# A vision-transformer layer on one core: image strips loaded piece by piece, expert weights loaded in later steps

## The chip, the cores and the metric

The kernel runs on one core of a Trainium2 chip. The metric is the device time of one execution in microseconds (us). Three runs of the kernel before gave a median of 1055.86 us (1052.46 to 1057.45).

## The reference, cut to what matters

64 images of 3 x 224 x 224 (float32) are cut into 14 x 14 patches of 16 x 16 and embedded in 128 features. The attention of one layer and a mixture-of-experts MLP follow:

```python
h = patches(x) @ tok_w.T + tok_b                   # (64, 196, 128)
h = h + attention(layernorm(h), Wq, Wkv, Wo)       # 8 heads of 64; h is taken as (S=64, B=196, D)
h = h + experts(layernorm(h), router_w, W1, b1, W2, b2)  # 6 experts of 341, gate from the mean over places
```

The attention runs over the 64 images at each of the 196 places, under a causal mask. The router mixes up to 6 experts per image with weights from a fixed table. The gate needs the mean over all 196 places, so the MLP can only begin when the attention of every place is done.

## The kernel before, in words

**Two phases.** Phase one embeds the patches and runs the attention; phase two (from about 750 us) is the MLP, over pairs of images. The change touches phase one only.

**Steps of phase one.** A tile holds one place (a row of the patch grid on each half of the partitions, two rows at a time, so a tile is 2 places x 64 images). A duo is two tiles; there are 49 duos, and `steps` walks the software pipeline from n = -3 to 50. Everything is unrolled. In step n each engine works on several duos at once: TensorE computes the scores of duo n (L840, 64 matmuls of 64x64), mixes the values of duo n-1 (L863, 64 matmuls of 64x64), values of n (L827 to L829), output projection of n-1 (L876), embedding of n+2 (L767, L780), keys and queries of n+1 (L729 to L731), and turns the probabilities (L850). VectorE masks, sums and normalises, and at the end of its step n copies patches of duo n+3 out of `xbuf` into `patch` (`pack`, L1074); each copy raises the semaphore `packed` by 1, four for each duo.

**The x buffer.** `xbuf` has two halves. One strip of the images (two rows of patches) is 7 duos, 14 tiles; half 0 holds the seven places on the left, half 1 the seven on the right. Tiles 0 to 6 of a strip come from half 0, tiles 7 to 13 from half 1. Each half is loaded by `load_x` in six DMAs (2 rows of patches x 3 channels) of 448 KB each, in packets of 448 bytes. The half of the next strip may be written when the last tile of this strip's half is packed: that is within duo 7r+3 for half 0 and at the end of duo 7r+6 for half 1.

**The queue of SyncE (SP)** issues nearly all DMAs, in program order. At the start: half 0 of the first strip, four attention weights, half 1, then, after a wait on `zeroed`, all thirteen DMAs of the expert weights (`mlp_w_in`; 1024 KB of W1 in two, 896 KB of W2 in two, nine small ones). After that, in each step n: `save_h1(n-1)` waits for `h1_done` (L1118 on VectorE) and stores the duo's result in two DMAs of 64 KB; and in two of each seven steps a whole half of x is issued in one go: half 0 in step n with n+3 = 7r+3, after a wait on `packed`, half 1 in step n with n+2 = 7r+6:

```python
                if a.k % HALF_W == HALF_W // 2 and more(a):
                    sp.wait_ge(packed, a.count(4, 2))
                    load_x(sp, next_strip(a), 0)
                if b.k % HALF_W == HALF_W - 1 and more(b):
                    sp.wait_ge(packed, b.count(4, 4))
                    load_x(sp, next_strip(b), 1)
```

The data of half 0 is first read in VectorE's step n+4, that of half 1 likewise four steps after its issue. ScalarE takes the expert weights (`mlp_w_in`) after step 46. The stored `h1` buffers are used again two steps later (`h1_saved`).

The functions that the diff touches:

Of the kernel before, what the change touches and what calls it, by code (L numbers as in the profile page):

```python
# [28 lines left out]
IMAGES, CHANNELS, SIDE, PATCH = 64, 3, 224, 16  # L29
GRID = SIDE // PATCH  # L30
# [9 lines left out]
HALF_ROWS = FEW * FF  # L40
HT = -(-HALF_ROWS // P)
# [10 lines left out]
HALF_W = GRID // 2  # L52
# [52 lines left out]
def steps(eng, step):  # L105


    for n in range(-3, DUOS + 2):
        step(Duo(0, n))
# [24 lines left out]
def pairs(eng, pair):  # L134


    for k in range(PEELED):
        pair(Pair(0, k))
    turns = (IPAIRS - PEELED - 1) // PAIR_BODY
    with eng.Fori(0, turns) as turn:  # L140
        for k in range(PEELED, PEELED + PAIR_BODY):
            pair(Pair(turn, k))
    for k in range(PEELED + turns * PAIR_BODY, IPAIRS):
        pair(Pair(0, k))


def build(nc, x, tok_w, tok_b, wq, wkv, wo, router_w, w1, b1, w2, b2, part_w, out):
    h1_dram = nc.dram_tensor("h1_dram", (IMAGES, PLACES, D), F32, kind="Internal").ap()
    ctx = ExitStack()
    with ctx:  # L150
        def sb(name, shape, dt=F32, at=ctx):
            return at.enter_context(nc.sbuf_tensor(name, shape, dt))

        def sem(name):
            return ctx.enter_context(nc.semaphore(name))
# [8 lines left out]
        b2_sb = sb("b2_sb", [EXPERTS, D])  # L164
        router_sb = sb("router_sb", [PARTS, D])
        routerT = sb("routerT", [P, PARTS])
        part_sb = sb("part_sb", [PARTS, EXPERTS])
# [9 lines left out]
        xbuf = sb("xbuf", [P, 2, CHANNELS * PATCH, HALF_W * PATCH], at=one)  # L177
# [78 lines left out]
        tw_in, bias_in, attn_w_in, mlp_w_in = sem("tw_in"), sem("bias_in"), sem("attn_w_in"), sem("mlp_w_in")  # L256
        x_in = [sem("x_in0"), sem("x_in1")]
# [3 lines left out]
        packed = sem("packed")  # L261
# [30 lines left out]

        block = ctx.enter_context(nc.Block())

        def load_x(eng, r, half):


            for a in range(2):
                src = x[:, :, bass.ds((2 * r + a) * PATCH, PATCH), half * HALF_W * PATCH:(half + 1) * HALF_W * PATCH]
                for c in range(CHANNELS):  # L300
                    eng.dma_start(xbuf[a * IMAGES:(a + 1) * IMAGES, half, c * PATCH:(c + 1) * PATCH, :],
                                  src[:, c, :, :]).then_inc(x_in[half], 16)
        X_DMAS = 2 * CHANNELS * 16
        MLP_DMAS = 13

# [42 lines left out]
        @block.sync  # L348
        def _(sp):
            load_x(sp, 0, 0)  # L350
            for dst, src in ((wq_raw, wq), (wk_raw, wkv[0:HEADS * DH, :]), (wv_raw, wkv[HEADS * DH:2 * HEADS * DH, :])):
                sp.dma_start(dst[:, :, :], src.rearrange("(t p) j -> p t j", p=P)).then_inc(attn_w_in, 16)
            sp.dma_start(wo_raw[:, :], wo).then_inc(attn_w_in, 16)
            load_x(sp, 0, 1)

            sp.wait_ge(zeroed, 5)
            full = (HT - 1) * P
            rest = HALF_ROWS - full
            w2_rows = w2.rearrange("e f d -> (e f) d")
            b1_flat = b1.rearrange("e f -> (e f)")  # L360
            for half in range(2):
                first, tile = half * HALF_ROWS, half * HT
                sp.dma_start(w1_raw[:, half, 0:HALF_ROWS].rearrange("p (e f) -> p e f", e=FEW),
                             w1[half * FEW:(half + 1) * FEW, :, :].rearrange("e d f -> d e f")).then_inc(mlp_w_in, 16)
                sp.dma_start(w2_raw[:, tile:tile + HT - 1, :],
                             w2_rows[first:first + full, :].rearrange("(t p) d -> p t d", p=P)).then_inc(mlp_w_in, 16)
                sp.dma_start(w2_raw[0:rest, tile + HT - 1, :], w2_rows[first + full:first + HALF_ROWS, :]).then_inc(mlp_w_in, 16)
                sp.dma_start(b1_rows[tile:tile + HT - 1, :],
                             b1_flat[first:first + full].rearrange("(t p) -> t p", p=P)).then_inc(mlp_w_in, 16)
                sp.dma_start(b1_rows[tile + HT - 1:tile + HT, 0:rest],  # L370
                             b1_flat[first + full:first + HALF_ROWS].rearrange("(o p) -> o p", o=1)).then_inc(mlp_w_in, 16)
            sp.dma_start(b2_sb[:, :], b2).then_inc(mlp_w_in, 16)
            sp.dma_start(router_sb[:, :], router_w).then_inc(mlp_w_in, 16)
            sp.dma_start(part_sb[:, :], part_w).then_inc(mlp_w_in, 16)


            def save_h1(m):

                sp.wait_ge(h1_done, m.count(2, 2))
                for a in range(2):  # L380
                    place = m.turn * (2 * GRID) + ((m.k // HALF_W * 2 + a) * GRID + m.k % HALF_W * 2)
                    sp.dma_start(h1_dram[:, bass.ds(place, 2), :],
                                 h1[a * IMAGES:(a + 1) * IMAGES, m.k % 2, :, :]).then_inc(h1_saved[m.k % 2], 16)

            def next_strip(m):
                return m.turn + (m.k // HALF_W + 1)

            def more(m):
                return m.looped() or m.real() and m.k // HALF_W + 1 < GRID // 2

            def step(n):
                if n.plus(-1).real():
                    save_h1(n.plus(-1))
                a, b = n.plus(3), n.plus(2)
                if a.k % HALF_W == HALF_W // 2 and more(a):

                    sp.wait_ge(packed, a.count(4, 2))
                    load_x(sp, next_strip(a), 0)
                if b.k % HALF_W == HALF_W - 1 and more(b):
                    sp.wait_ge(packed, b.count(4, 4))  # L400
                    load_x(sp, next_strip(b), 1)

            steps(sp, step)
            for k in range(2):
                sp.wait_ge(h1_saved[k], 32 * ((DUOS + 1 - k) // 2))

            def load_h1(j):
                if j.number() not in (0, 1):
                    sp.wait_ge(o_done, j.count(1, -1))
                for b in range(2):  # L410
                    img = j.count(2, b)
                    sp.dma_start(h1_in[:, j.k % 2, 2 * b:2 * b + 2, :],
                                 h1_dram[bass.ds(img, 1), :, :].rearrange("o (p a) d -> (o p) a d", a=2)
                                 ).then_inc(h1_loaded[j.k % 2], 16)

            def save(j):
                sp.wait_ge(o_done, j.count(1, 1))
                for b in range(2):
                    img = j.count(2, b)
                    sp.dma_start(out[bass.ds(img, 1), :, :].rearrange("o (p a) d -> (o p) a d", a=2),  # L420
                                 o_sb[:, j.k % 2, 2 * b:2 * b + 2, :]).then_inc(o_saved[j.k % 2], 16)

            def pair(j):
                load_h1(j)
                if not j.first():
                    save(j.plus(-1))
                if j.last():
                    save(j)
            pairs(sp, pair)
            for k in range(2):  # L430
                sp.wait_ge(o_saved[k], 32 * IPAIRS // 2)
# [958 lines left out]
```

## Time and profile before

| | |
|---|---|
| median of three runs | 1055.86 us (1052.46 to 1057.45) |
| profiled execution | 1058.13 us, of which the program's span is 1056.3 us |
| TensorE matmul busy | 1003.6 us, 95% of the span |
| TensorE weight loads busy | 942.1 us (89%) |
| VectorE, ScalarE, GpSimd busy | 717.6, 708.1, 227.2 us |
| mean granted TensorE clock | 0.979 of full speed |
| moved by DMA | 63.33 MB; x in 84 DMAs of 448 KB |

The busy time of TensorE is a sum over a pipelined engine with modelled ends, so the 95% is read as "TensorE sets the pace", not as "TensorE is at its peak". What it loses is seen in its idle gaps and in the length of its steps. "issue" as the releaser of a gap means that the engine waited for nothing that the profile shows as a semaphore. Packets of the kind "instruction" in the DMA views are the engines' own program text being fetched.

### The profile page before, as it was taken

The page shows a single profiled execution, that of the slowest core. Times are in us where ns is not written, and L with a number is a line of the kernel's source. Part 1 is how long each engine was busy: PE and PEld are TensorE (multiplying, and loading weights), DVE is VectorE, ACT ScalarE, POOL GpSimd, SP SyncE. Part 2 cuts the span into 40 slices and gives each one's busy share as a digit, 9 for nine tenths or more (in the row PEclk, how much of TensorE's full clock was granted, in tenths as well). Part 3 has the DMA queues.
Part 4 walks back from the last instruction along what each step waited for, and adds up shares of the span by engine and source line. Part 5 has one row for each costly group of instructions (what it writes and reads, how often), then busy time and mean ns, then how long its engine had stood idle before and what let it go on. Part 6 is the DMA issues. An engine that isn't in the chain of part 4 may idle for free.

```text
span 1056.3 us, 32848 instructions
## 1 busy us (share of the span) xinstructions
PE 1003.6 (95%) x12553; PEld 942.1 (89%) x12553; DVE 717.6 (68%) x2226; ACT 708.1 (67%) x1525; POOL 227.2 (22%) x255
## 2 busy tenths in 40 slices
PE   7899999999999998999999989997799999999998
PEld 4789899999899998989989989986699999999997
DVE  1566566666666665666666767775588888888887
ACT  1556666667567665667665656664488888888885
POOL 2133232333332232333222333223000000000000
PEclk9999999999999999999999999997699999999999
DMA  9961634347070707070734240000011111111111
GB/s 183 179 102 29 95 58 71 61 68 114 14 110 20 111 13 115 13 116 13 114 61 65 50 79 12 13 11 12 17 38 40 47 46 46 46 42 37 43 46 49
DMA packets 114656, 63.33 MB, mean 60 GB/s; under 512 B 90939, under 2 KB 114264, under 8 KB 114520
## 3 DMA queue, kind: packets, MB, share of 16 engines
q1 hardware_dynamic: 114232, 60.98, 32.0%
q8 instruction: 95, 1.56, 0.7%
q10 hardware_dynamic: 288, 0.46, 0.2%
q14 instruction: 41, 0.34, 0.1%
HBM read 48.58 MB, written 12.85 MB: 58 GB/s over the span
## 4 chain that ended last, share of the span: by engine, by line
PE 92%; issue 2%; DVE 2%; DMA 1%; ACT 1%; SPq 1%; POOL 0%; DVEq 0%; ACTq 0%
PE bank L780 12%; PE bank L729 10%; PE bank L731 10%; PE bank L730 10%; PE bank L876 9%; PE bank L767 6%; PE s_ps L840 5%; PE bank L863 5%; PE bank L850 4%; PE bank L985 4%; PE bank L827 3%; PE s_ps L731 2%; PE s_ps L729 2%; PE s_ps L730 2%; PE bank L829 2%
## 5 line engine op out<-in xcount | busy, mean ns | idle before, releaser
L481 POOL TENSOR_TENSOR sm<-sm,smax 128x512 f32<-128x512 f32 x98 | 100.3, 1044 | 406.5 <-DVE smax L1104 406.5
L680 ACT ACTIVATE g<-bank,b_col 128x392 f32<-128x392 f32 x256 | 150.7, 589 | 54.2 <-PE bank L731 44.1
L780 PE MATMUL bank<-twT,xT 128*128 128x128 f32 x1176 | 143.4, 279 | 3.6 <-issue 2.3
L1287 DVE TENSOR_TENSOR g_lo<-g,g_hi 128x392 fp32r<-128x392 f32 x192 | 108.4, 565 | 55.2 <-ACT g_hi L688 52.4
L780 PEld LDWEIGHTS bank<-twT,xT 128*128 128x128 f32 x1176 | 138.6, 196 | 6.8 <-issue 5.2
L609 ACT ACTIVATE pT<-bank 128x512 f32<-128x512 f32 x98 | 58.4, 596 | 126.6 <-PE bank L850 126.6
L488 POOL TENSOR_TENSOR pe_<-pe_,sinv 128x512 f32<-128x512 f32 x98 | 100.3, 1045 | 111.5 <-DVE sinv L1110 111.5
L587 ACT ACTIVATE qk<-bank 128x512 f32<-128x512 f32 x196 | 113.3, 594 | 14.4 <-PE bank L731 3.6
L729 PE MATMUL bank<-zT_hi,qk_hi 128*128 128x256 f32 x392 | 115.4, 294 | 0.9 <-DVE zT_lo L1145 0.9
L731 PE MATMUL bank<-zT_lo,qk_hi 128*128 128x256 f32 x392 | 111.5, 284 | 0.0
L730 PE MATMUL bank<-zT_hi,qk_lo 128*128 128x256 f32 x392 | 111.3, 284 | 0.0
L729 PE MATMUL bank<-zp_hi,w_hi 128*128 128x392 f32 x256 | 109.5, 428 | 0.0
L563 ACT ACTIVATE xT<-bank 128x384 f32<-128x384 f32 x196 | 85.6, 495 | 29.8 <-PE bank L767 28.7
L1118 DVE TENSOR_TENSOR h<-bank,h 128x128 f32<-128x128 f32 x98 | 23.9, 287 | 119.6 <-PE bank L876 119.6
L578 ACT ACTIVATE oT<-bank 128x512 f32<-128x512 f32 x98 | 53.3, 595 | 75.4 <-PE bank L863 75.4
L876 PE MATMUL bank<-woT,oT 128*128 128x128 f32 x784 | 98.1, 279 | 3.5 <-issue 2.8
L876 PEld LDWEIGHTS bank<-woT,oT 128*128 128x128 f32 x784 | 93.8, 196 | 3.8 <-issue 2.9
L731 PE MATMUL bank<-zp_lo,w_hi 128*128 128x392 f32 x256 | 88.5, 346 | 0.0
L730 PE MATMUL bank<-zp_hi,w_lo 128*128 128x392 f32 x256 | 87.8, 343 | 0.0
L1097 DVE TENSOR_TENSOR sm<-s_ps,mask 128x512 f32<-128x512 f32 x98 | 63.0, 684 | 35.0 <-PE s_ps L840 35.0
L767 PE MATMUL bank<-ident,patch 128*128 128x128 f32 x588 | 80.0, 273 | 2.2 <-DVE patch L1074 2.2
L729 PEld LDWEIGHTS bank<-zT_hi,qk_hi 128*128 128x128 f32 x392 | 75.6, 193 | 1.6 <-DVE zT_lo L1145 1.2
(154 smaller groups left out, 2296.0 us busy)
## 6 DMA issues: line engine op xcount, KB each, us to landing
xbuf<-in_x SPq DMA_DIRECT2D x84, 448.0 KB, 10.3
h_dram<-h SPq DMA_DIRECT2D x98, 64.0 KB, 2.1
h_in<-h_dram SPq DMA_DIRECT2D x64, 98.0 KB
out<-o_sb SPq DMA_DIRECT2D x64, 98.0 KB
w_raw<-in_L_ffn_W SPq DMA_DIRECT2D x2, 511.5 KB
w_raw<-in_L_ffn_W SPq DMA_DIRECT2D x2, 448.0 KB
tw_raw<-in_L_tok_w ACTq DMA_DIRECT2D x1, 384.0 KB, 3.7
wq_raw<-in_L_attn_Wq SPq DMA_DIRECT2D x1, 256.0 KB, 8.7
```

What stands on the lines that cost most here:

```text
L481: pool.tensor_tensor(sm[:, e, :, :], sm[:, e, :, :], smax[:, e, :].unsqueeze(2).to_broadcast([P, HEADS, IMAGES]), ALU.subtract).then_inc(s ...
L488: pool.tensor_tensor(pe_[:, e, :, :], pe_[:, e, :, :], sinv[:, e, :].unsqueeze(2).to_broadcast([P, HEADS, IMAGES]), ALU.mult).then_inc(p_r ...
L563: act.activation(xT[:, e, 3 * h:3 * h + 3, :], xT_ps[e][h][:, 0:3 * P].rearrange("p (k t) -> p k t", t=P), ACT.Copy).then_inc(xT_done, 1)
L587: act.activation(qk[:, i % 2, t:t + 2, :, :, :].rearrange("p t a e k -> p t (a e k)"), kq_ps[i][:, :].rearrange("p (t x) -> p t x", x=2 * ...
L680: act.activation(g[:, ring(j, s, halves, 4), :], bank[ring(j, s, halves, 3)][:, 0:PT], ACT.Gelu, bias=b1_col[:, t:t + 1]).then_inc(gelu_do ...
L729: pe.matmul(o, a_hi, b_hi, start=start, stop=False)
L730: pe.matmul(o, a_lo, b_hi, start=False, stop=False)
L731: return pe.matmul(o, a_hi, b_lo, start=False, stop=stop)
L767: mm = pe.transpose(xT_ps[e][h][:, k * P:(k + 1) * P], patch[:, e, row:row + ROWS8, :].rearrange("p r c -> p (r c)"), ident[:, :])
L780: mm = pe.matmul(h_ps[:, e * D:(e + 1) * D], xT[:, e, k, :], twT[:, k, :], start=(k == 0), stop=(k == KT - 1))
L876: mm = pe.matmul(y_ps[:, e * D:(e + 1) * D], oT[:, e, t, :], woT[:, t, :], start=(t == 0), stop=(t == PAIRS - 1))
L1287: dve.tensor_tensor(g_lo[:, b, :], g[:, b, :], g_hi[:, b, :].bitcast(F32), ALU.subtract).then_inc(g_ready, 1)
```

## The change

`load_x` is now a loop over six calls of `load_piece`, each one DMA of 448 KB; the first strip is loaded as before. The later strips are issued one piece at a time. With K = 7r+3 (half 0) or 7r+6 (half 1): piece 0 goes out in step K-3, pieces 1 and 2 in step K-2, pieces 3 and 4 in step K-1, piece 5 in step K. The odd pieces are issued right behind `save_h1`, the even ones behind a wait for `packed` of duo n+3, which now stands in every step. The expert weights go out in steps 3 and 10 (W1, 512 KB each), 6 and 13 (W2, 448 KB each), 17 and 20 (the rest rows and b1) and 24 (three small ones), behind the odd piece.

```diff
+        def load_piece(eng, r, half, piece):
+            a, c = piece // CHANNELS, piece % CHANNELS
+            src = x[:, :, bass.ds((2 * r + a) * PATCH, PATCH), half * HALF_W * PATCH:(half + 1) * HALF_W * PATCH]
+            eng.dma_start(xbuf[a * IMAGES:(a + 1) * IMAGES, half, c * PATCH:(c + 1) * PATCH, :],
+                          src[:, c, :, :]).then_inc(x_in[half], 16)
+
         def load_x(eng, r, half):
-            for a in range(2):
...
+            for piece in range(2 * CHANNELS):
+                load_piece(eng, r, half, piece)
...
-            for half in range(2):
-                first, tile = half * HALF_ROWS, half * HT
+            def load_w1(half):
...
+            def load_mlp(k):
+                if k in (3, 10):
+                    load_w1(k // 10)
+                elif k in (6, 13):
+                    load_w2(k // 10)
+                elif k in (17, 20):
+                    load_rest(k // 20)
+                elif k == 24:
+                    load_small()
...
+            def load_for(m, piece):
+                half = {HALF_W // 2: 0, HALF_W - 1: 1}.get(m.k % HALF_W)
+                if half is not None and more(m):
+                    load_piece(sp, m.k // HALF_W + 1, half, piece)
 
             def step(n):
                 if n.plus(-1).real():
                     save_h1(n.plus(-1))
-                a, b = n.plus(3), n.plus(2)
-                if a.k % HALF_W == HALF_W // 2 and more(a):
-
-                    sp.wait_ge(packed, a.count(4, 2))
-                    load_x(sp, next_strip(a), 0)
-                if b.k % HALF_W == HALF_W - 1 and more(b):
-                    sp.wait_ge(packed, b.count(4, 4))
-                    load_x(sp, next_strip(b), 1)
+                a = n.plus(3)
+                load_for(n.plus(2), 1)
+                load_for(n.plus(1), 3)
+                load_for(n, 5)
+                load_mlp(n.k)
+                if n.real() and a.real():
+                    sp.wait_ge(packed, a.count(4, 4))
+                load_for(a, 0)
+                load_for(n.plus(2), 2)
+                load_for(n.plus(1), 4)
```

## Rows read from the trace of the kernel before

**Rows 1.** The page: TensorE's busy time, and the 40 slices.

```profile
PE 1003.6 (95%) x12553; PEld 942.1 (89%) x12553; DVE 717.6 (68%) x2226; ACT 708.1 (67%) x1525; POOL 227.2 (22%) x255
PE   7899999999999998999999989997799999999998
PEclk9999999999999999999999999997699999999999
DMA  9961634347070707070734240000011111111111
```

**Rows 2.** Waits of TensorE, 51 to 678 us: total us, times, longest.

```profile
PE bank L863 <- issue: 10.2, 7, 4.0
PE s_ps L790 <- issue: 2.8, 1, 2.8
PE bank L876 <- issue: 2.8, 1, 2.8
PE bank L780 <- issue: 2.3, 2, 1.3
PE s_ps L799 <- issue: 2.0, 1, 2.0
PE bank L829 <- issue: 0.7, 1, 0.7
```

**Rows 3.** Timeline of TensorE where a step begins: start, us, instructions.

```profile
51.25 0.56 PE L840 MATMUL s_ps<-qk 64*64 64x64 f32 x22
...
423.00 1.16 PE L840 MATMUL s_ps<-qk 64*64 64x64 f32 x64
423.98 1.11 PE L863 MATMUL bank<-pT,v 64*64 64x64 f32 x64
425.03 0.50 PE L827 MATMUL bank<-wv_hi,zT_hi 128*128 128x512 f32 x1
...
436.57 0.85 PE L840 MATMUL s_ps<-qk 64*64 64x64 f32 x41
...
678.06 0.75 PE L840 MATMUL s_ps<-qk 64*64 64x64 f32 x36
```

**Rows 4.** Busy time by stretch: a disturbed step, then an undisturbed one.

```profile
403.60:423.00 19.40, 15.38 (x223) 14.38 (x223) 9.11 (x34) 9.26 (x23) 4.09 (x4) 0.91 0.70 105
423.00:436.60 13.60, 13.60 (x227) 13.05 (x226) 9.15 (x34) 9.35 (x23) 4.09 (x4) 1.00 0.06 13
```

**Rows 5.** Timeline of TensorE: where it resumes after a wait.

```profile
156.14 0.39 PE L863 MATMUL bank<-pT,v 64*64 64x64 f32 x10 [1.35 <-issue]
...
352.29 0.39 PE L829 MATMUL bank<-wv_hi,zT_lo 128*128 128x512 f32 x1 [0.70 <-issue]
...
409.58 0.35 PE L863 MATMUL bank<-pT,v 64*64 64x64 f32 x9 [4.02 <-issue]
...
613.27 0.44 PE L790 MATMUL s_ps<-ident,z 128*128 128x128 f32 x2 [2.80 <-issue]
```

**Rows 6.** DMA, 51 to 678 us: queues (packets, MB, share).

```profile
q1 hardware_dynamic: 81880, 38.79, 38.5%
q8 instruction: 78, 1.28, 0.9%
```

**Rows 7.** Busy time, 51.2 to 678.1 us.

```profile
51.20:678.10 626.90, 606.11 (x9772) 578.64 (x9770) 406.93 (x1415) 408.55 (x924) 180.07 (x176) 0.99 0.40 64
```

**Rows 8.** Timeline of SP's issues: start, us spent issuing.

```profile
33.16 2.40 SPq L363 DMA_DIRECT2D w_raw<-in_L_ffn_W  x1
...
150.37 10.47 SPq L301 DMA_DIRECT2D xbuf<-in_x  x6
...
397.42 11.06 SPq L301 DMA_DIRECT2D xbuf<-in_x  x6
...
429.24 1.11 SPq L382 DMA_DIRECT2D h_dram<-h  x2
```

**Rows 9.** The line of the x loads; the DMA's rate, 401 to 413 us.

```profile
L301 SPq DMA_DIRECT2D xbuf<-in_x x84: 601/2144/3897, 0.8 to 608.0; - x84
DMA to landing us min/median/max: 5.1/10.3/12.3
DMA packets 4761, 2.12 MB, mean 176 GB/s; under 512 B 4760, under 2 KB 4760, under 8 KB 4760
```

**Rows 10.** DMA, 397.0 to 402.4 us: rate in 40 equal slices.

```profile
GB/s 0 0 30 167 212 76 0 61 197 190 38 0 0 30 86 103 73 123 189 219 256 315 335 342 265 216 183 183 159 173 173 173 169 173 176 183 166 179 169 176
```

**Rows 11.** Timeline of VectorE: the patch copies of the undisturbed step.

```profile
433.49 1.13 DVE L1074 COPY patch<-xbuf 128x384 f32<-128x384 f32 x4
```

More of the change, by code:

```diff
@@ L293, in build @@
         block = ctx.enter_context(nc.Block())
-        def load_x(eng, r, half):
-            for a in range(2):
[L299 to L302, printed above, removed]
+        def load_piece(eng, r, half, piece):
[3 more added lines that the diff above has]
+                          src[:, c, :, :]).then_inc(x_in[half], 16)
+        def load_x(eng, r, half):
+            for piece in range(2 * CHANNELS):
+                load_piece(eng, r, half, piece)
         X_DMAS = 2 * CHANNELS * 16
@@ L360, in _, with load_w2, load_rest @@
             b1_flat = b1.rearrange("e f -> (e f)")
-            for half in range(2):
-                first, tile = half * HALF_ROWS, half * HT
+            def load_w1(half):
                 sp.dma_start(w1_raw[:, half, 0:HALF_ROWS].rearrange("p (e f) -> p e f", e=FEW),
                              w1[half * FEW:(half + 1) * FEW, :, :].rearrange("e d f -> d e f")).then_inc(mlp_w_in, 16)
+            def load_w2(half):
+                first, tile = half * HALF_ROWS, half * HT
                 sp.dma_start(w2_raw[:, tile:tile + HT - 1, :],
                              w2_rows[first:first + full, :].rearrange("(t p) d -> p t d", p=P)).then_inc(mlp_w_in, 16)
+            def load_rest(half):
+                first, tile = half * HALF_ROWS, half * HT
                 sp.dma_start(w2_raw[0:rest, tile + HT - 1, :], w2_rows[first + full:first + HALF_ROWS, :]).then_inc(mlp_w_in, 16)
@@ L371, in _, with load_small @@
                              b1_flat[first + full:first + HALF_ROWS].rearrange("(o p) -> o p", o=1)).then_inc(mlp_w_in, 16)
-            sp.dma_start(b2_sb[:, :], b2).then_inc(mlp_w_in, 16)
-            sp.dma_start(router_sb[:, :], router_w).then_inc(mlp_w_in, 16)
-            sp.dma_start(part_sb[:, :], part_w).then_inc(mlp_w_in, 16)
+            def load_small():
+                sp.dma_start(b2_sb[:, :], b2).then_inc(mlp_w_in, 16)
+                sp.dma_start(router_sb[:, :], router_w).then_inc(mlp_w_in, 16)
+                sp.dma_start(part_sb[:, :], part_w).then_inc(mlp_w_in, 16)
+            def load_mlp(k):
[7 more added lines that the diff above has]
+                    load_small()
             def save_h1(m):
@@ L383, in save_h1 @@
                                  h1[a * IMAGES:(a + 1) * IMAGES, m.k % 2, :, :]).then_inc(h1_saved[m.k % 2], 16)
-            def next_strip(m):
-                return m.turn + (m.k // HALF_W + 1)
             def more(m):
-                return m.looped() or m.real() and m.k // HALF_W + 1 < GRID // 2
+                return m.real() and m.k // HALF_W + 1 < GRID // 2
+            def load_for(m, piece):
+                half = {HALF_W // 2: 0, HALF_W - 1: 1}.get(m.k % HALF_W)
+                if half is not None and more(m):
+                    load_piece(sp, m.k // HALF_W + 1, half, piece)
             def step(n):
```

## The prediction

> **What bounds the kernel.** I read the page first: TensorE is busy 95% of the span, and phase one (the first 27 slices) shows nines nearly throughout [rows 1]. The DMA row alternates between 0 and 7 there, which is the two bursts of x in every seven steps. So TensorE sets the pace, and the change can only gain what TensorE loses to those transfers. Three views size that.
>
> First, the timeline. An undisturbed step lasts 436.57 - 423.00 = 13.57 us. From the start of step 1 to the start of step 45, 44 steps take 678.06 - 51.25 = 626.8 us [rows 3], where 44 x 13.57 = 597.1 would do. The excess is **29.7 us**, 2.8% of the time, and it is the ceiling of what can be gained.
>
> Second, the waits. In this stretch TensorE waits for nothing but "issue", 20.8 us in 13 waits [rows 2]. Three of the four longest are followed by a drop of the granted clock: the step from 403.6 us has 0.91 of full speed on average, the next one 1.00 [rows 4], that is a spell at 1.2 instead of 2.4 GHz: 0.09 x 19.4 = 1.7 us lost. Three such spells (5 us) and some 0.3 us of slower work around each wait (4 us) make up the other 9 us.
>
> Third, what the "issue" waits are. Queue 8 carries 78 instruction packets, 16.4 KB each, in the stretch [rows 6], while TensorE runs 9772 matmuls and 9770 loads [rows 7]: one packet for each 251 of them, about 256 with its semaphore instructions. Counting every TensorE record, the eleven waits over 0.4 us all stand a whole number of 256 records apart. So each is a block of TensorE's own instructions that came too late, and nearly all lie in or just behind a burst: a burst of six pieces starts at 397.42, and TensorE stands 4.02 us until 409.58 [rows 5, 8]. The same DMA engines carry both, and they are full (176 GB/s) while the burst lasts [rows 9].
>
> **How much slack a block has.** I estimate that a block is asked for one block (256 records) ahead of its use; undisturbed packets begin within about a microsecond of that point. The slack is how long TensorE takes for those 256 records, and it depends on where they lie in the step of some 455. The 128 small matmuls of L840 and L863 with their 128 loads pass in 425.03 - 423.00 = 2.0 us [rows 3]; elsewhere 256 records take up to 12 us. Nine steps are 4095 records, sixteen blocks 4096, so the pattern repeats each nine steps: two blocks of sixteen have a slack of 2.7 to 3.2 us, two of 4.0 to 4.6, two of 5.6 to 5.9, the rest over 6.5. Undisturbed, a block needs about 2.8 us from request to resumption (the tightest just fit, two of them lose 0.3 us). The tight ones are asked for at the very end of a step or at the start of the next (steps 3/4, 7/8, 12/13, 16/17, 21/22, 25/26, 30/31, 34/35, 39/40, 43/44). Four of these met a burst before and gave the waits of 1.35, 0.70, 4.02 and 2.80 us [rows 5]; the other seven are at roomier blocks (4.0 to 7.2 us), which met the middle or end of a burst and were delayed by 3 to 6 us.
>
> **The change, part by part.**
> *Removed: the bursts.* A burst queues pieces faster than they move: a lone issue costs 0.6 us, the median in a burst 2.1 and the longest 3.9, and landing takes from 5.1 us (the first) to 12.3 (the last) [rows 9]. With one piece (448 KB = 459 kB; at 176 GB/s 2.6 us) a block can be delayed by 2.6 us and a little, not by 3 to 6. Every block with a slack over 5.5 us then fits: 2.8 + 2.6 = 5.4. Of the 29.7 us, the waits of these and of the 4.0 to 4.6 blocks go nearly whole.
>
> *Added: a piece at the worst moment.* The odd piece goes out behind the save, at 429.24 + 1.11 = 7.4 us into the step [rows 8]; its data, with 128 kB of the save, is through by about 12.2 us (1.4 us from the issue at 397.42 until the rate climbs at 398.9 [rows 8, 10], then 0.7 + 2.6). It is out of the way. The even piece waits for the four patch copies, which end 434.62 - 423.00 = **11.6 us** into the step [rows 11]. Its data runs from 13.0 us to 2.1 us into the next step, over the window in which the tight blocks are asked for: those of steps 7, 16, 25 at 12.4 us (0.8 us behind the issue) and those of 3/4, 12/13, 21/22, 30/31, 39/40 at 0.1 us of the next step (2.1 us behind it). The two at 34/35 and 43/44 meet no even piece. Eight tight blocks instead of four meet x.
>
> *Price of one meeting.* Lower bound: nothing, since a tight block just fits undisturbed and may slip in between packets. Upper bound: what is left of the piece, 2.6 us, or all of it. The nearest rows are the two that met the start of a burst: 1.35 us (asked 1.3 us behind the issue at 150.37) and 0.70 us (2.5 us behind another) [rows 5, 8]. I take 0.6 us of waiting for the first three, 1.3 us for the other four, and 0.3 us of slower work with each: 3 x 0.9 + 4 x 1.6 = 9.1 us. The block of step 3/4 also finds W1's 512 KB ahead of it (3 us more at the same rate): 2.4 us, 0.3, and 1.7 us for the slow clock, 4.4 us. The blocks of slack 4.0 to 4.6 lose perhaps 1 us in all, and some 3 us of the present excess has no tie to x (late blocks of other engines, the 0.3 us above). Sum left: 9.1 + 4.4 + 1 + 3 = **17.5 us** of 29.7, a gain of **12.2 us**.
>
> *Expert weights.* Their issue at the start costs SP 33.2 to 49.4 us, all behind work that nobody waits for; TensorE's waits before 51 us are for the first x and for VectorE and ScalarE. Gone from there: nothing gained. The two waits at 60 and 68 us are behind this backlog and the first burst; they are in the 29.7. In steps 6, 10, 13, 17, 20 and 24 the weights go out at 8 us into the step, and no tight block is asked for before they are through (6 and 13 have no even piece). They are wanted after step 46.
>
> *The wait for `packed` in each step.* It stands in SP's queue ahead of the next `save_h1`, but is met 11.6 us into the step, and the save's own wait is met 6.2 us into the next. SP's W1 issue (0.4 to 2.4 us [rows 8]) ends by 10.5 us. Cost: nothing.
>
> *Later arrival of x.* Piece 5 is issued 7.4 us into step K and lands 5 us later; VectorE reads the half 10.5 us into step K+1. The margin is about 11 us, 8 with W1 behind it. Cost: nothing.
>
> **Sum.** 1058.1 - 12.2 = 1045.9 for the profiled execution; that one was 2.3 us above the median, so 1043.7, rounded to **1044 us**.
>
> **A rule weighed against the rows.** The Trainium skill, DMA: Bandwidth & Descriptors, section Queues, rings and completion order, says that each DMA engine goes round its queues packet by packet and may drain up to 64 descriptors of one before it turns to the next. By it a lone piece delays a block as much as a burst does, since 64 packets of 448 bytes are one piece's share of an engine. The bursts' delays of over 5 us speak for more than this rule's one turn, so the sum does not use it; it is the slower rival's mechanism.
>
> **Rivals.**
> *A. The stalls all but vanish.* If a block that meets a lone piece slips in between its packets, only the 3 us without a tie to x and about 1 us stay: 1055.9 - 25.7 = 1030 us. For it: only 0.70 us at 352.29, with three pieces already issued. Against: 1.35 us at 156.14. Chance 0.2.
> *B. The stalls move.* Mean cost of the eight meetings 2.5 to 3.6 us: 24 to 33 us left, 1050 to 1059 us. Chance 0.13.
> *C. Slower.* Each of the eight meetings is delayed by the whole drain of 2.6 us. The wait is then 2.8 + 2.6 - 2.9 = 2.5 us, like the waits after which the clock fell, so 2.5 + 0.3 + 1.7 = 4.5 us each, 36 us for eight; 1.7 us for each of four blocks of slack 4.4; 3 us for W1 and 3 without a tie to x: 49 us, 19 us more than now, 1075 us. It decides from 3.3 us for each of the eight. For it: 2.80 and 4.02 us of waiting at tight blocks in bursts; against: those had four pieces or more queued. Chance 0.12.
> *D. "issue" has another cause, and the change does nothing:* 1056 us. The Trainium skill, Runtime: NRT & Kernel Launch, section Instruction fetch mechanics, calls the crossing of a 16 KB block mostly hidden. Against it: the 256-record spacing and the place of the waits. Chance 0.03.
> The forecast has 0.52 (1036 to 1050).
>
> **Range and chances.** The low end takes in most of A, the high end B and the nearer part of C: 1029 to 1061 us. Half a percent (5.3 us) is about what a measurement can tell from no change. Faster by more (under 1050.6): the forecast, A and a little of B, 0.75. Same: most of B, and D, 0.15. Slower: C less its edge, 0.10.
>
> **What would show it.** Right: "issue" waits of TensorE at 7/8 to 39/40 in the places named, 0.3 to 2 us each, none at blocks with over 5.5 us of slack; the even pieces issued 11.6 us into a step; pieces landing 4 to 5 us after issue; steps between at 13.57 us; no wait for `xbuf`. Wrong: waits of 2.5 us with a fallen clock at each tight block (C), none (A), or unchanged ones away from the pieces (D); a wait of VectorE's patch copy for x.

## The result: 25.7 us faster, and the profile after

| | before | changed |
|---|---|---|
| median | 1055.41 us (1052.46 to 1057.45, 4 runs) | 1029.74 us (1029.32 to 1030.68, 4 runs) |
| ratio | | 0.976, interval 0.9735 to 0.9785 |
| profiled execution, its span | 1058.13, 1056.3 us | 1029.91, 1028.1 us |

The direction was forecast and the time lies just inside the range (1029 to 1061), but the gain is twice the 12.2 us that the sum gave. Rival A, "the stalls all but vanish" (1030 us, chance 0.2), is what happened.

The page of the changed kernel answers to [rows 1]. The DMA row no longer alternates, and TensorE's row is nines from the third slice to the end of phase one.

```profile
PE 995.9 (97%) x12553; PEld 935.8 (91%) x12553; DVE 718.4 (70%) x2226; ACT 708.4 (69%) x1525; POOL 226.9 (22%) x255
PE   8899999999999999999999999984999999999998
PEclk9999999999999999999999999996799999999999
DMA  9634323443342334233323330001011111111111
```

The waits of TensorE in the changed kernel from 51 to 655 us answer to [rows 2]: one line, 1.3 us, where there were 20.8.

```profile
PE bank L889 <- issue: 1.3, 4, 0.6
```

The first matmul of step 1 and of step 45, as in [rows 3] (L866 is L840 of before), and the same stretch by its busy times, as in [rows 7]. The steps take 651.34 - 51.14 = 600.2 us, 26.6 us less than before and 3.1 us over 44 x 13.57 us. The matmuls and loads are the same to within a few records, and so are queue 8's 78 instruction packets (the last line; [rows 6]): what went is waiting alone.

```profile
51.14 0.46 PE L866 MATMUL s_ps<-qk 64*64 64x64 f32 x16
...
651.34 0.34 PE L866 MATMUL s_ps<-qk 64*64 64x64 f32 x8
```

```profile
51.10:651.30 600.20, 598.82 (x9768) 573.30 (x9766) 407.20 (x1414) 408.99 (x923) 179.89 (x176) 1.00 0.34 71
```

```profile
q8 instruction: 78, 1.28, 1.0%
```

The rest of the 28.2 us between the spans is 1.5 us in step 47 (13.92 us before, 12.43 now). Before, the granted clock fell at 714 us, within that step, behind a wait for the probabilities which both kernels have. In the changed kernel it fell at 699 us, one step later. Which of the two happens is not the change's doing: in `x_only`, described below, the pieces go out at the same times, it fell at 684 us, again within step 47 (13.88 us), and that kernel is as fast.

The line of the x loads, as in [rows 9], shows lone pieces: the median issue takes 0.65 us instead of 2.1, and a piece lands 5.0 us after its issue instead of 10.3.

```profile
L300 SPq DMA_DIRECT2D xbuf<-in_x x84: 595/652/3802, 0.8 to 603.8; - x84
DMA to landing us min/median/max: 4.6/5.0/11.3
```

### The profile page after: what moved, and what is told of

Its sections match the earlier page's. It is cut to its first block, busy times and chain, and to the rows that moved or that the text cites. A ratio compares the mean times of both kernels' runs of the same rounds, so it can differ in the third digit from the quotient of the medians.

```text
span 1028.1 us, 32859 instructions
## 1 busy us (share of the span) xinstructions
PE 995.9 (97%) x12553; PEld 935.8 (91%) x12553; DVE 718.4 (70%) x2226; ACT 708.4 (69%) x1525; POOL 226.9 (22%) x255
## 4 chain that ended last, share of the span: by engine, by line
PE 95%; DVE 2%; ACT 1%; issue 1%; POOL 0%; DMA 0%; DVEq 0%; ACTq 0%
PE bank L806 12%; PE bank L755 10%; PE bank L757 10%; PE bank L756 10%; PE bank L902 9%; PE bank L793 6%; PE s_ps L866 5%; PE bank L889 5%; PE bank L876 4%; PE bank L1011 4%; PE bank L853 3%; PE s_ps L757 2%; PE s_ps L755 2%; PE s_ps L756 2%; PE bank L854 2%; PE bank L855 2%
## 5 line engine op out<-in xcount | busy, mean ns | idle before, releaser
L806 PE MATMUL bank<-twT,xT 128*128 128x128 f32 x1176 | 140.0, 275 | 1.4 <-ACT xT L589 1.3
L806 PEld LDWEIGHTS bank<-twT,xT 128*128 128x128 f32 x1176 | 135.4, 192 | 2.3 <-ACT xT L589 1.5
L546 POOL COPY ewp<-ewall 128x12 f32 (+1 forms) x32 | 14.2, 445 | 291.7 <-DVE y L1339 271.0
```

The lines of the kernel that those rows point to most:

```text
L806: mm = pe.matmul(h_ps[:, e * D:(e + 1) * D], xT[:, e, k, :], twT[:, k, :], start=(k == 0), stop=(k == KT - 1))
```

## The experiments

Ten kernels, in four groups. "Step" times are counted from the first matmul of a step's scores. A **tight block** is one of the eight 256-record blocks of TensorE's instructions with 2.7 to 3.2 us of slack that meet x pieces, as in the prediction. Ratios are to the kernel before, measured beside them.

### Which half of the change does it: `x_only` and `weights_only`

```diff
 # x_only: pieces as in the changed kernel, weights at the start
-                load_mlp(n.k)
...
+            for k in (3, 6, 17, 10, 13, 20, 24):
+                load_mlp(k)
             steps(sp, step)
```

> x in pieces as in the changed kernel, but all expert weights at the start as before. If the bursts of x are the whole cause: 1029 to 1032 us, at most one wait near 60 us left over from the backlog of the weights. If the backlog of the weights at the start mattered: 1033 us or more, with TensorE's issue waits at 60 and 68 us back.

Measured: 1029.15 us (1028.84 to 1030.56), ratio 0.9749 (0.9718 to 0.978). No issue wait of TensorE over 0.15 us is left between 51 and 680 us, and the 44 steps are 1.3 us over 44 x 13.57 us.

```diff
 # weights_only: in step(n), bursts as before, weights in later steps
+                load_mlp(n.k)
+                a, b = n.plus(3), n.plus(2)
+                if a.k % HALF_W == HALF_W // 2 and more(a):
+                    sp.wait_ge(packed, a.count(4, 2))
+                    load_x(sp, a.k // HALF_W + 1, 0)
...
```

> Expert weights spread as in the changed kernel, x in bursts of six as before. Bursts are the cause: 1052 to 1056 us (at most the two waits at 60 and 68 us, 2.9 us in all, may go), issue waits of TensorE around 20 us. If spreading the weights is what helps: under 1045 us.

Measured: 1057.18 us (1050.82 to 1061.64), ratio 1.0006 (0.9983 to 1.0029). The waits of TensorE, 51 to 690 us, sum to 19.8 us:

```profile
PE bank L887 <- issue: 10.3, 5, 3.8
PE s_ps L814 <- issue: 3.3, 1, 3.3
PE bank L900 <- issue: 1.9, 1, 1.9
PE bank L804 <- issue: 1.9, 2, 1.2
PE s_ps L823 <- issue: 1.7, 1, 1.7
PE bank L853 <- issue: 0.7, 1, 0.7
```

The time is 1 us above the range expected for bursts as the cause: the waits at 60 and 68 us, which might have gone, are still there (1.21 and 0.42 us). The bursts of x are the whole cause. Spreading the weights is worth nothing that can be measured, with the bursts or without them.

### When a lone piece goes out: `even_early`, `even_earlier`, `even_late`

Three versions were to move the even pieces within their step and leave all else. `even_late` turned out not to move them.

```diff
 # even_early
                 if n.real() and a.real():
-                    sp.wait_ge(packed, a.count(4, 4))
-                load_for(a, 0)
+                    sp.wait_ge(packed, a.count(4, 1))
                 load_for(n.plus(2), 2)
                 load_for(n.plus(1), 4)
+                if n.real() and a.real() and a.k % HALF_W in (HALF_W // 2, HALF_W - 1):
+                    sp.wait_ge(packed, a.count(4, 2 if a.k % HALF_W == HALF_W // 2 else 4))
+                load_for(a, 0)
 # even_earlier: as even_early, but pieces 2 and 4 behind
+                    sp.wait_ge(h0_done, n.plus(2).count(2, 2))
 # even_late: the changed kernel, and behind its wait
+                    sp.wait_ge(z_ready, n.plus(1).count(2, 2))
```

> The even pieces go out 0.5 to 0.8 us earlier in their step: pieces 2 and 4 behind the first patch copy (10.8 us into the step), piece 0 of half 0 behind the second (11.1), piece 0 of half 1 unchanged. In the changed kernel the tight instruction blocks start at 12.9 us of the step, just as the piece's first packet does (13.0). Theory ORDER (a block waits for whatever x data was queued ahead of it; the changed kernel is saved by 0.1 us of phase): seven tight blocks now stand behind 1.9 to 2.2 us of data, waits of 1.5 to 2.2 us each, 1042 to 1050 us. Theory DEPTH (a lone piece never costs more than half a microsecond, only several queued pieces do): 1029 to 1033 us.

> As even_early, but pieces 2 and 4 go out behind the bias addition of the step (9.7 us into it), so their data runs from 11.1 to 13.7 us. ORDER: the tight blocks at 12.9 us stand behind 0.8 us of data (waits of 0.7 us for five, 2 us for two), and blocks asked for at 10.9 us with a slack of 4.1 us now lose about 1 us: 1036 to 1043 us. DEPTH: 1029 to 1033 us.

> The even pieces go out later, behind z of the next duo (about 13.4 us into the step); their data runs from 14.8 us, well behind the tight blocks at 12.9 us. ORDER: the 0.2 to 0.8 us that steps 8, 17, 26 and 35 still lose in the changed kernel go, nothing new comes: 1027 to 1029.5 us. DEPTH: no change from the changed kernel, 1029 to 1031 us.

| kernel | even pieces issued | median, us | ratio and interval |
|---|---|---|---|
| even_earlier | 9.8 us (2, 4), 11.2 or 11.7 us (0) | 1033.76 (1032.54 to 1034.52) | 0.979 (0.976 to 0.9821) |
| even_early | 10.8 us (2, 4), 11.2 or 11.7 us (0) | 1036.53 (1032.94 to 1039.56) | 0.9812 (0.9771 to 0.9853) |
| changed kernel | 11.7 us | 1029.74 (1029.32 to 1030.68) | 0.976 (0.9735 to 0.9785) |
| even_late | 11.7 us | 1030.19 (1029.14 to 1031.73) | 0.9763 (0.9729 to 0.9796) |

`even_late` tests nothing: the added wait was met already. Its step 7 begins at 132.32 us and its even piece goes out 11.65 us later, as in the changed kernel. It is in effect a second execution of the changed kernel, and its time is the same.

```profile
143.97 0.65 SPq L300 DMA_DIRECT2D xbuf<-in_x  x1
```

Issuing most even pieces 0.5 to 0.8 us earlier costs 6.8 us between the medians; issuing pieces 2 and 4 1.9 us earlier, and piece 0 as in even_early, costs 4.0. The rows show how, at the block of step 7. That step begins at 132.54 us in the changed kernel and at 132.53 in even_early. SP issues the even piece at these times (start, us; first the changed kernel, then even_early):

```profile
144.20 0.65 SPq L300 DMA_DIRECT2D xbuf<-in_x  x1
```

```profile
143.70 0.65 SPq L300 DMA_DIRECT2D xbuf<-in_x  x1
```

The DMA traffic of the changed kernel from 145.4 to 146.4 us, in 40 slices of 0.025 us, and its queue 8 in that window. The one high slice is the 16 KB packet of instructions, at 145.45 us, 12.9 us into the step. The x packets (54 to 90 GB/s at first) begin 0.17 us behind it; over the eight tight blocks this lead is 0.06 to 0.19 us.

```profile
GB/s 0 0 655 0 0 0 0 0 0 54 72 90 54 54 72 90 72 143 72 143 108 125 143 161 161 179 125 90 54 54 108 197 233 215 233 358 305 340 305 287
...
q8 instruction: 1, 0.02, 5.8%
```

In even_early the x packets begin at 145.1 us. The block's packet comes only at 146.98 us (the high slice of the second view, 146.9 to 148.4 us), where the piece is nearly through:

```profile
GB/s 0 0 0 0 0 0 0 0 0 0 0 0 0 0 0 19 74 111 80 99 185 167 179 241 272 309 309 284 290 315 346 334 340 247 229 210 185 198 173 173
```

```profile
GB/s 143 143 580 179 167 131 119 155 120 72 96 48 48 48 24 36 12 12 0 0 0 0 0 0 0 0 0 0 0 0 0 0 0 0 0 0 0 0 0 0
...
q8 instruction: 1, 0.02, 6.1%
```

It is 1.5 us later, and TensorE stands in the next step; likewise in steps 17 and 26 (rows of even_early; the second fence is even_earlier). In even_earlier the piece of step 16 goes out at 9.8 us, so less of it is left at 12.9; that of step 7 goes out at 11.16 us in both, so the 0.6 us between the two first rows is not the issue time's doing:

```profile
150.00 0.39 PE L891 MATMUL bank<-pT,v 64*64 64x64 f32 x10 [1.93 <-issue]
...
274.64 0.38 PE L891 MATMUL bank<-pT,v 64*64 64x64 f32 x9 [1.65 <-issue]
...
399.17 0.35 PE L891 MATMUL bank<-pT,v 64*64 64x64 f32 x9 [1.56 <-issue]
```

```profile
149.17 0.39 PE L891 MATMUL bank<-pT,v 64*64 64x64 f32 x10 [1.35 <-issue]
...
272.61 0.38 PE L891 MATMUL bank<-pT,v 64*64 64x64 f32 x9 [1.08 <-issue]
```

So a lone piece does delay a block if its packets come first (theory ORDER): in even_early the packets of the seven tight blocks whose piece goes out earlier start 1.0 to 1.9 us later than in the changed kernel. DEPTH, by which a lone piece is harmless, is out. ORDER was too high in two places. Of the seven tight blocks only three lost 1.6 to 1.9 us in even_early. The four whose window begins in the next step (steps 13, 22, 31, 40) lost at most 0.6 us each although their packets were as late: TensorE reaches these blocks 2.8 to 3.3 us into the step, the other three at 1.7. And the blocks of slack 4.1 us in even_earlier lost nothing. ORDER's forecast for later pieces (1027 to 1029.5 us) stays untested. What steps 8, 17 and 26 still lose differs between executions with the pieces at the same times: 0.24, 0.54 and 0.81 us in the changed kernel, 0.51, 0.50 and 0.47 in even_late, 0.24, 0.27 and 0.22 in x_only. Steps 35 and 44, whose tight blocks meet no even piece, lose 0.47 and 0.44 us in the changed kernel. So no row ties this loss to the even piece.

### How many pieces go out together: `pairs_late`, `pairs_at_save`, `threes_late`

```diff
 # pairs_late: behind the wait for packed, 11.7 us into the step; no odd pieces
+                for m, piece in ((a, 0), (n.plus(2), 2), (n.plus(1), 4)):
+                    load_for(m, piece)
+                    load_for(m, piece + 1)
 # pairs_at_save: behind save_h1, 7.4 us into the step
+                for m, piece in ((n.plus(2), 0), (n.plus(1), 2), (n, 4)):
...
+                    load_for(m, piece)
+                    load_for(m, piece + 1)
 # threes_late: behind the wait for packed
+                for m, piece in ((a, 0), (n.plus(2), 3)):
+                    for more_of in range(3):
+                        load_for(m, piece + more_of)
```

> Two pieces together 11.6 us into six of seven steps, none behind the save. ORDER: tight blocks (12.9 us) still start ahead of the data and lose no more than in the changed kernel; the blocks asked for 0.3 to 0.5 us into the next step with a slack of 4.4 and 5.7 us now stand behind up to 5 us of data: waits of about 2 us for four and 1 us for four, 1038 to 1047 us. If only the tight blocks matter whatever is queued: 1029 to 1032 us.

> Two pieces together behind the save, 7.4 us into six of seven steps; data from 8.8 to about 14.7 us. ORDER: all of the tight blocks at 12.9 us that meet a pair stand behind 1.8 us of data, the blocks asked for at 10.9 us (slack 4.1) behind 3.8 us, those at 9.3 us (slack 5.6) behind 5 us: 15 waits of 1 to 2.5 us, 1045 to 1058 us. If queueing two pieces is harmless as such: under 1036 us.

> Three pieces together 11.6 us into four of seven steps. ORDER: eight blocks asked for early in the next step (slack 4.4 to 7.1 us) stand behind 7 us of data: waits of 2 to 5 us each, six of them with a fallen clock, 1050 to 1065 us. If waits only come from six queued pieces: under 1036 us.

| kernel | median, us | ratio and interval |
|---|---|---|
| pairs_late | 1043.51 (1041.92 to 1045.97) | 0.9897 (0.9861 to 0.9932) |
| pairs_at_save | 1033.68 (1032.98 to 1034.54) | 0.9799 (0.9767 to 0.983) |
| threes_late | 1047.74 (1041.93 to 1048.79) | 0.9931 (0.991 to 0.9952) |

pairs_late went as ORDER said, in time and in place. The tight blocks still slip in ahead (longest wait there 0.55 us). The four blocks of slack 4.3 to 4.6 us, asked for early in the next step, now find two pieces ahead of them. Rows where TensorE resumes:

```profile
168.56 0.94 PE L899 MATMUL bank<-woT,oT 128*128 128x128 f32 x6 [1.90 <-issue]
...
293.18 0.83 PE L899 MATMUL bank<-woT,oT 128*128 128x128 f32 x6 [2.25 <-issue]
...
419.94 0.82 PE L899 MATMUL bank<-woT,oT 128*128 128x128 f32 x5 [1.63 <-issue]
...
545.43 0.72 PE L899 MATMUL bank<-woT,oT 128*128 128x128 f32 x5 [2.09 <-issue]
```

Between 160.5 and 165.7 us 0.87 MB of x goes by and no packet of queue 8; the block's comes in the stretch behind it, 165.7 to 167.4 us, with the last of the pair's data. It starts 4.2 us into step 9. In pairs_at_save, where no x moves then, the same block's packet starts 0.84 us into that step: it is 3.3 us late here.

```profile
q1 hardware_dynamic: 1948, 0.87, 95.4%
```

```profile
q1 hardware_dynamic: 123, 0.05, 21.4%
q8 instruction: 1, 0.02, 5.4%
```

pairs_at_save and threes_late show that ORDER is not a strict queue. In the first, blocks asked for at 9.3 and 10.9 us of a step started at 10.3 to 11.2 us, with most of the pair still to come, and 1045 to 1058 us were forecast where 1033.7 came. What it lost is mainly four waits of 1.1 to 1.4 us, in steps 4, 17, 26 and 35. In threes_late the blocks that lost most (steps 9, 18 and 36) started 3.8 to 4.6 us into the step, much as with pairs (4.2 to 4.5), though a third piece was behind. The longest wait there was 2.56 us where about 5 had been forecast:

```profile
169.78 0.94 PE L899 MATMUL bank<-woT,oT 128*128 128x128 f32 x6 [2.56 <-issue]
```

This profiled execution was the fastest of eight, 5.8 us under the median, so the others lose more than its rows show, and that TensorE never waits longer in them is not shown.

Blocks that are wanted later in the step start later too. In threes_late the packet of step 33 starts at 7.01 us, where it starts at 1.76 us in even_early: 5.3 us late. The largest such delay is 3.8 us with pairs (step 18: 4.52 us, 0.70 in the kernel before) and 4.9 us in the bursts of six (step 15 of the kernel before: 6.71 us, 1.77 in even_early). A block asked for while a cluster of pieces runs thus waits up to about 5 us, two pieces' drain (2 x 2.6 us), not for the whole queue. A longer cluster also catches more blocks. This leans towards the rule weighed in the prediction, that a DMA engine takes a bounded turn from one queue and then changes: the Trainium skill, DMA: Bandwidth & Descriptors, section Queues, rings and completion order. One turn of 64 descriptors would be one piece here, while up to two were measured, and no run shows what makes it two.

### Whether the waits are block boundaries: `before_shifted`, `after_shifted`

```diff
-            for i in range(16):
+            for i in range(12):
                 pe.matmul(bank[3][:, :], ident[:, :], mask[:, :, :].rearrange("p h k -> p (h k)"), start=True, stop=True)
```

> The kernel before with four of sixteen warm-up matmuls of TensorE left out at the start (they run while it waits for the first x), which is 16 instruction records (two matmuls and two loads each). BLOCKS (a wait stands where a 256-record block of TensorE's own instructions begins): every issue wait stands 16 records later in its step; a wait that stood ahead of the last 9 of the 64 L863 matmuls stands ahead of the last one, those at L850 to L876 likewise move on by about 8 matmuls. Time within 1045 to 1062 us. If the waits hang on data or on the step's phase instead: same places as before.

> The changed kernel with the same shift of 16 records. BLOCKS: the windows of the tight blocks of steps 7, 16, 25, 34 and 43 now cover the fast stretch almost wholly (slack 2.3 instead of 2.8 us), so their steps lose about 1 us each instead of 0.5, others lose less: 1029 to 1033 us. No other theory expects a change.

Measured: before_shifted 1059.62 us (1057.88 to 1061.68), ratio 1.005 (1.0031 to 1.0068); after_shifted 1030.61 us (1030.33 to 1030.94), ratio 0.9777 (0.9742 to 0.9811). The waits moved as expected. Two that stood ahead of the last 10 and 9 matmuls of L863 [rows 5] now stand ahead of the last 2 and 1, eight matmuls on:

```profile
156.19 0.27 PE L863 MATMUL bank<-pT,v 64*64 64x64 f32 x2 [2.06 <-issue]
...
412.85 0.21 PE L863 MATMUL bank<-pT,v 64*64 64x64 f32 x1 [3.38 <-issue]
```

By the count of TensorE's records, all eleven waits over 0.4 us between 51 and 620 us stand at the same remainder of 256, within one record, as the eleven before. So four matmuls left out at the start move waits that come up to 570 us later: they are block boundaries. The time of these two kernels says little about alignment, since the shift had a price of its own: before the first x was there TensorE now idled 2.9 us, the granted clock fell, and step 0 began at 41.5 us instead of 39.0 (rows of before_shifted and of before up to there; the third number from the end is the clock):

```profile
0.00:41.50 41.50, 31.29 (x150) 22.95 (x150) 10.23 (x38) 10.80 (x24) 7.81 (x25) 0.92 1.10 192
```

```profile
0.00:39.00 39.00, 30.41 (x161) 21.05 (x161) 10.07 (x38) 10.51 (x24) 7.82 (x25) 1.00 1.11 182
```

From step 1 to step 47 before_shifted takes 1.4 us more than before. In after_shifted the expectation named the wrong blocks: steps 8, 17, 26 and 35 lose 0.1 to 0.4 us, steps 4, 13, 22, 31 and 40 lose 0.3 to 0.7. In those five the block's packet now comes behind the even piece, 1.8 to 2.1 us into the step, where it starts at 12.9 or 13.0 us of the step before in the changed kernel. So they do meet the piece. Their place has moved 16 records on, though, and TensorE reaches them only some 4.1 us into the step, so these losses are no price for the unshifted kernel.

## Why the prediction was off

**Right.** The ceiling of 29.7 us, the cause (TensorE's own instruction blocks delayed by bursts), the eight tight blocks, the price of nothing for the moved weights, the added wait and the later x, and that the kernel gets faster. The even piece does start 11.7 us into the step. No new wait for `xbuf` appeared.

**The step that failed** is "Price of one meeting", 9.1 + 4.4 us for eight meetings. Measured, the three steps behind the first kind (8, 17, 26) lose 0.24, 0.54 and 0.81 us, and the other five nothing: 1.6 us in all where 13.5 had been set, 11.9 us less. Of these, 10.8 us are the five blocks priced at 4 x 1.6 + 4.4 us. The smaller terms were too high as well: the blocks of slack 4.0 to 4.6 us lose nothing (1 us set), and of what has no tie to x 1.5 us are left (3 set). That makes 3.1 us left in the steps instead of 17.5; the clock of step 47 adds 1.5 us. Between the spans the gain is then 26.6 + 1.5 = 28.1 us; it is 25.7 between the medians, since the profiled execution of the kernel before took 2.7 us more than its median. The 1.5 us are no effect of the change, as x_only shows. The only TensorE wait over 0.4 us left in the steps is this one of the changed kernel:

```profile
393.92 0.35 PE L889 MATMUL bank<-pT,v 64*64 64x64 f32 x9 [0.55 <-issue]
```

**What was wrong in it** is the time of the request. I put it where TensorE's record count stands one block ahead: 12.4 us into the step for three blocks, 0.1 us into the next step for five. In the changed kernel the packets of all eight start at 12.9 or 13.0 us of the step. That is ahead of the even piece's first packet in the changed kernel, by 0.17 us in the row shown. My "2.1 us behind the issue" for five blocks was in truth 1.2 us, before any data moved (it starts at 13.1 us). The trace of the kernel before had it already: the packet in the undisturbed step 3, which begins at 81.10 us, starts at 94.05 us, 12.95 us into the step (the high slice of the DMA rate, 93.5 to 94.5 us).

```profile
GB/s 0 0 0 0 0 0 0 0 0 0 0 0 0 0 0 0 0 0 0 0 0 0 655 0 0 0 0 0 0 0 0 0 0 0 0 0 0 0 0 0
```

That both kinds start at one time suggests that the block is asked for by the sequencer, which runs ahead of the engine until a semaphore holds it; this was not tested.

The price of these blocks looks too high as well: in even_early four of the five do meet a lone piece and lose at most 0.6 us each, not 1.6, though that piece went out 0.5 to 0.8 us earlier than the one priced. TensorE reaches them 1.1 to 1.6 us later than the first three.

**The mechanism was sound, its place was not.** even_early moved most of the same pieces by 0.5 to 0.8 us and gave waits of the kind forecast at three blocks (1.9, 1.7 and 1.6 us, where 0.6 had been taken for them and 2.5 for rival C). Its time, 1036.5 us, is nearer to the forecast than the changed kernel's. That the changed kernel escapes these meetings by 0.06 to 0.19 us is luck: nothing in the change aims at it. The W1 block of step 3/4, which should have cost 4.4 us, escaped in the same way.

**Rivals.** A was right, and not for the reason given (blocks slip in between packets) but because they come first. B and C need the even pieces earlier in the step or in clusters; pairs_late reached 1043.5 and threes_late 1047.7 us, still below B's 1050. D is ruled out by before_shifted. The Trainium skill's "mostly hidden" for the crossing of a 16 KB block (Runtime: NRT & Kernel Launch, section Instruction fetch mechanics) holds in this kernel with lone pieces (3.1 us over 44 steps) and not with bursts (29.7 us).

**Still open:** the 0.2 to 0.8 us that steps 8, 17 and 26 lose with lone pieces, whether later even pieces would change it, and what bounds a block's delay at about two pieces. No version beat the changed kernel clearly; x_only, at 1029.15 us, is the same within the spread.

## What to carry to other kernels

In a long unrolled kernel the engine's own instructions are fetched by DMA, and data traffic can delay them, as it did here: look for waits on "issue" that stand a fixed number of instructions apart and coincide with bursts, and issue large prefetches in single pieces of 2 to 3 us of traffic rather than all at once. Before pricing such a meeting, read from the trace when the instruction packets themselves start in undisturbed steps; a count of executed instructions put the request of five blocks 0.8 us later than the packet itself began, and 0.5 to 0.8 us of phase decided 7 us.

## What the runs showed of the hardware

- A 16 KB instruction packet that arrives behind x traffic started 1.0 to 1.9 us late behind one piece of 448 KB (even_early), up to 3.8 us late behind two (pairs_late), up to 5.3 behind three (threes_late), and up to 4.9 in the bursts of six (the kernel before).
- Where the packet starts 0.06 to 0.19 us ahead of the first x packet, the step lost at most 0.8 us (the changed kernel).
- Leaving out 16 instruction records at the start moved waits that come up to 570 us later by 16 records, within one. The same four matmuls kept the clock up while TensorE waited for the first x: without them its mean over the first 41.5 us was 0.92 instead of 1.00 (a spell at 1.2 GHz), and step 0 began 2.5 us later.
